# The sum over heads of each pair's first batch: one VectorE reduction in place of three GpSimd additions

### What is the reference?

```python
def xattn(x, context, Wq, Wkv, Wout, bout):           # x, context: (64, 64, 256)
    q = einsum('oc,bcn->bon', Wq, x)                   # 8 heads x 64
    k, v = split(einsum('oc,bcm->bom', Wkv, context))
    attn = softmax(einsum('bhdi,bhdj->bhij', q, k))    # 256 x 256 per head
    out = einsum('bhij,bhdj->bhid', attn, v)           # then heads joined to 512 rows
    return einsum('oc,bcn->bon', Wout, out) + bout[None, :, None]

def ffn(x):                                            # tokens of 256, 704 inner
    return (silu(x @ gate_w.T * gate_s) * (x @ up_w.T * up_s)) @ down_w.T * down_s

x = x + xattn(layernorm(x), ctx)
x = x + ffn(layernorm(x))
```

### Which lines change?

The additions of batch a leave GpSimd's list. VectorE's list gets one entry, `total:a@6`, between `h_lo:0@7` and `eps@1`: a reduction over the head axis of `heads`, seen through a rearranged view in which heads are innermost (a stride of 64 values), straight into `yT`. Batch b keeps its three additions. The waits on the finished sum name `total` for batch a and `sum` for batch b.

```diff
--- before.py
+++ after.py
@@ -51,12 +51,12 @@
 """)
 DVE_ORDER = orders("""
     g_lo:b@5 nmr2@7 rsum:0a@6 norm:0a@6 stats@1 k_lo:a@4 g_lo:a@4 mean@1 xt_lo@7 max:2a@4 max:3a@4 k_lo:b@4
-    gate:0@7 nmr@2 gate:1@7 up:1@7 up:0@7 rsum:0b@6 h_lo:1@7 norm:0b@6 h_lo:0@7 eps@1 rsum:1b@6 norm:1b@6 max:3b@4
+    gate:0@7 nmr@2 gate:1@7 up:1@7 up:0@7 rsum:0b@6 h_lo:1@7 norm:0b@6 h_lo:0@7 total:a@6 eps@1 rsum:1b@6 norm:1b@6 max:3b@4
     max:2b@4 max:0a@4 max:1a@4 finish@7 max:1b@4 x2@6 stats2@6 rsum:1a@5 mean2@6 norm:1a@5 eps2@6 max:0b@4
 """)
 POOL_ORDER = orders("""
     x_lo@4 p_lo:1a@6 p_lo:0a@6 rstd2@7 p_lo:3b@6 p_lo:1b@6 p_lo:0b@6 c_lo@3 rstd@2 p_lo:2b@6 p_lo:3a@5 p_lo:2a@5
-    sum:0a@6 sum:1a@6 sum:2a@6 sum:0b@6 sum:1b@6 sum:2b@6
+    sum:0b@6 sum:1b@6 sum:2b@6
 """)
 SP_ORDER = orders("""
     move_lo:b@4 load_pair@6 move_hi:a@4 store@7 move@3 load_x@0 load_c@1 move_lo:a@3 move_hi:b@3
@@ -294,6 +294,10 @@
 
         def batches_of(pr):
             return [At(pr.g, 4, 2 * pr.off + odd, NB) for odd in range(2)]
+
+
+        SUMMED = {"a": "total", "b": "sum"}
+        LAST_SUM = {"a": 0, "b": 2}
 
 
         READER = {"mx": ("max", lambda k, i: 2 * k + i), "av": ("norm", lambda k, i: k), "k": ("k_lo", lambda k, i: 0),
@@ -549,7 +553,7 @@
             def y_rows(pr, k, where):
                 dst = bank(int(where[1]))
                 for e in batches_of(pr):
-                    pe.wait_ge(done["sum"], count("sum", e, 2))
+                    pe.wait_ge(done[SUMMED[whose(e)]], count(SUMMED[whose(e)], e, LAST_SUM[whose(e)]))
                 for it in range(IT):
                     last = nc.tensor.transpose(dst[:, it * P:(it + 1) * P],
                                                yT[:, pr.off % 2, it].rearrange("p b c -> p (b c)"), ident[:])
@@ -772,9 +776,15 @@
             def normalise(e, hg):
                 dve.wait_ge(done["rsum"], count("rsum", e, hg))
                 if hg == first("norm", e):
-                    wait(dve, done["sum"], count("sum", e.back(2), 2))
+                    wait(dve, done[SUMMED[whose(e)]], count(SUMMED[whose(e)], e.back(2), LAST_SUM[whose(e)]))
                 V.tensor_tensor(heads[:, e.off % 2, :, hg * HG:(hg + 1) * HG, :], weighted(e, hg)[:, :, :, 0:D],
                                 rsum[:, e.off % 2, hg].to_broadcast([P, IT, HG, D]), ALU.mult).then_inc(done["norm"], 1)
+
+            def head_total(e, k):
+                dve.wait_ge(done["norm"], count("norm", e, final("norm", e, range(2))))
+                wait(dve, done["yt"], count("yt", pair_of(e).back(2)))
+                V.tensor_reduce(yT[:, e.off // 2 % 2, :, e.off % 2, :], heads[:, e.off % 2].rearrange("p t h d -> p t d h"),
+                                AX_X, ALU.add).then_inc(done["total"], 1)
 
             def k_rest(e, k):
                 dve.wait_ge(done["k_hi"], count("k_hi", e))
@@ -870,7 +880,7 @@
                 V.scalar_tensor_tensor(out=y_out[:, slot, :], in0=in_bank("down", pr)[:, 0:N], scalar=1.0 / SC,
                                        in1=x2[:, slot, :], op0=ALU.mult, op1=ALU.add).then_inc(done["finish"], 1)
 
-            does = {"max": max_reduce, "rsum": row_sums, "norm": normalise, "k_lo": k_rest, "h_lo": h_rest,
+            does = {"max": max_reduce, "rsum": row_sums, "norm": normalise, "total": head_total, "k_lo": k_rest, "h_lo": h_rest,
                     "g_lo": g_rest, "stats": ln_stats, "mean": ln_mean, "eps": ln_eps, "nmr": ln_shift, "x2": residual,
                     "stats2": ln2_stats, "mean2": ln2_mean, "eps2": ln2_eps, "nmr2": ln2_shift, "xt_lo": xt_rest,
                     "gate": silu_gate, "up": times_up, "finish": finish}
```

### What did one profiled run look like?

One profiled execution on the slowest core, in us unless ns is written; L12 is line 12 of the kernel. 1 busy time (PEld: TensorE's weight loads), 2 busy tenths in 40 slices (PEclk: granted clock), 3 DMA queues, 4 the chain that ended last, 5 costly groups with the idle time before them and its releaser, 6 DMA issues.

```text
span 946.8 us, 32623 instructions
## 1 busy us (share of the span) xinstructions
PE 862.8 (91%) x12458; PEld 680.7 (72%) x12458; DVE 753.4 (80%) x1280; ACT 764.6 (81%) x1035; POOL 767.9 (81%) x584
## 2 busy tenths in 40 slices
PE   3678999999999999999999999999999999999984
PEld 3356777777777777777777777777777777777773
DVE  5767888888888888888888888888888888888652
ACT  2387898888888988888899888888988888889841
POOL 1137888988888899888888988888889888888990
PEclk9989999999999999999999999999999999999996
DMA  6433332334333323333432333333323333332100
GB/s 168 104 82 85 100 90 78 85 94 104 79 97 102 80 69 89 101 88 87 102 100 66 80 91 101 82 94 102 80 72 90 96 92 85 99 94 75 32 14 12
DMA packets 68134, 81.40 MB, mean 86 GB/s; under 512 B 13104, under 2 KB 43184, under 8 KB 68080
## 3 DMA queue, kind: packets, MB, share of 16 engines
q1 hardware_dynamic: 68080, 80.65, 33.0%
HBM read 15.60 MB, written 4.19 MB: 21 GB/s over the span
## 4 chain that ended last, share of the span: by engine, by line
POOL 25%; issue 24%; ACT 18%; PE 16%; DVE 14%; SPq 1%; POOLq 1%; DMA 1%; ACTq 0%; DVEq 0%
POOL p_lo L925 19%; ACT p_f L628 6%; ACT p_hi L608 5%; DVE nmax L760 4%; POOL heads L940 4%; PE duo L489 3%; PE duo L501 3%; ACT kk_hi L608 3%; PE duo L490 3%; PE duo L586 2%; DVE heads L776 2%; DVE duo L846 1%; ACT late L691 1%; PE duo L575 1%; DVE late L838 1%
## 5 line engine op out<-in xcount | busy, mean ns | idle before, releaser
L925 POOL TENSOR_TENSOR p_lo<-p_f,p_hi 128x1024 f16<-128x1024 f32 x256 | 540.9, 2135 | 82.2 <-ACT p_hi L608 82.2
L760 DVE TENSOR_REDUCE nmax<-duo 128x4 f32<-128x1024 f32 x256 | 303.4, 1218 | 38.9 <-PE duo L501 38.9
L628 ACT ACTIVATE p_f<-duo 128x1024 f32<-128x1024 f32 x256 | 252.5, 1028 | 88.2 <-PE duo L490 87.0
L608 ACT ACTIVATE p_hi<-p_f 128x1024 f16<-128x1024 f32 x256 | 259.8, 1057 | 0.0
L489 PE MATMUL duo<-xc,km 128*128 128x256 f16 x1024 | 240.4, 276 | 8.8 <-ACT p_f L628 7.7
L490 PE MATMUL duo<-xc,km 72*128 72x256 f16 x1024 | 240.0, 275 | 0.0
L519 PE MATMUL duo<-g_hi,p_hi 128*128 128x65 f16 x2048 | 196.5, 195 | 3.4 <-POOL p_lo L925 1.9
L521 PE MATMUL duo<-g_hi,p_lo 128*128 128x65 f16 x2048 | 196.6, 194 | 0.0
L520 PE MATMUL duo<-g_lo,p_hi 128*128 128x64 f16 x2048 | 196.4, 193 | 0.0
L519 PEld LDWEIGHTS duo<-g_hi,p_hi 128*128 128x128 f16 x2048 | 187.1, 98 | 6.7 <-issue 2.1
L520 PEld LDWEIGHTS duo<-g_lo,p_hi 128*128 128x128 f16 x2048 | 186.6, 99 | 0.8
(11 more groups left out here) (92 smaller groups left out, 1471.9 us busy)
## 6 DMA issues: line engine op xcount, KB each, us to landing
km<-kk_hi SPq DMA_DIRECT2D x128, 256.0 KB, 3.7
km<-kk_lo SPq DMA_DIRECT2D x128, 128.0 KB, 2.3
xc<-stage SPq DMA_DIRECT2D x64, 96.0 KB, 2.2
x_in<-in_x_dram SPq DMA_DIRECT2D x32, 128.0 KB, 2.1
c_in<-in_ctx_dram SPq DMA_DIRECT2D x32, 128.0 KB, 2.1
xc<-stage SPq DMA_DIRECT2D x64, 64.0 KB, 2.0
x_pair<-in_x_dram SPq DMA_DIRECT2D x32, 128.0 KB, 2.1
out_dram<-late SPq DMA_DIRECT2D x32, 128.0 KB, 1.7
```

Source lines behind the costliest of these rows:

```text
L608: return nc.scalar.activation(o, i, ACT.Copy)
L628: nc.scalar.activation(p_f[:, e.off % 2, u].rearrange("p h n -> p (h n)"), in_bank("s", e, u), ACT.Exp).then_inc(done["exp"], 1)
L760: V.tensor_reduce(nmax[:, e.off % 2, it, 4 * odd:4 * odd + 4], in_bank("mx", e, it, odd).rearrange("p (h n) -> p h n", n=N), AX_X, ALU.max ...
L925: G.tensor_tensor(row(p_lo[:, e.off % 2, u]), row(p_f[:, e.off % 2, u]), row(p_hi[:, e.off % 2, u]), ALU.subtract).then_inc(done["p_lo"], 1)
```

### How fast was the old version?

| | |
|---|---|
| time, median of 3 runs | 948.03 us (946.45 to 948.59) |
| profiled execution | 948.64 us, span 946.8 us |
| TensorE matmul busy | 862.8 us, 91% |
| GpSimd busy | 767.9 us, 81% |
| ScalarE busy | 764.6 us, 81% |
| VectorE busy | 753.4 us, 80% |
| `p_lo` on GpSimd (L925), 256 | 540.9 us, mean 2135 ns |
| maxima on VectorE (L760), 256 | 303.4 us, mean 1218 ns |
| additions of heads on GpSimd (L940, 128x512 and 128x256), 128 | 127.7 us, mean 998 ns |
| normalisation on VectorE (L776), 128 | 88.5 us, mean 692 ns |
| shares of the chain that ended last | GpSimd 25%, issue 24%, ScalarE 18%, TensorE 16%, VectorE 14% |

### What was expected?

A loop of VectorE, TensorE and ScalarE waiting on each other was taken to bind, not one engine. GpSimd's gain counted nothing; 32 pairs x 0.7 us = 22 us slower gave 970 us, 8 times in 10 between 956 and 984.

### What happened to the run time?

The edit cost 7.5% of the run time.

The kernel with the change takes 1019.44 us (median of 4, 1014.08 to 1021.28) against 948.25 us before (median of 4): a ratio of 1.0752, 95% interval 1.0734 to 1.077. That is 71 us more, 2.2 us for each of the 32 pairs, where 22 us in all was forecast. The profiled execution took 1021.28 us with a span of 1019.5 us.

What follows compares the result with a forecast made beforehand.

Steps and rivals of the forecast that it cites:

- GpSimd's relief is worth nothing: GpSimd's additions: losing about 2.6 us per pair gains at most 1.0 us, and the later normalisation takes that away.
- GpSimd's 25% share of the chain: Rival: GpSimd's row binds and waits absorb TensorE's late scores; up to 0.5 us per pair back, 932 us; faster: chance 0.06.
- A VectorE reduction ahead of that normalisation: Second batch's last normalisation ends near 472.15 instead of 471.01 us; scores 0.9 us late, second exponential and what follows 0.7.
- The 0.3 us that TensorE had in hand: Scores start 0.3 us after the normalisation; with it ending near 472.15 they start near 472.2, 0.9 us later.
- The further 0.2 us: At ScalarE's second exponential: scores 0.9 us late, but this begins near 473.3 instead of 472.6, only 0.7 us late.
- The reduction takes about 1.15 us: VectorE's added reduction over 1024 values per partition, priced from two reductions of that size taking 2.35 us.
- a slower strided reduction: High end of the range, 984 us: VectorE's reduction over strided values takes longer than the one over PSUM.
- TensorE just shifts, at its full speed: TensorE's next maxima and the FFN products follow 0.7 us later per pair, with nothing giving it back: 22 us.

### Why was the prediction wrong: the direction held, the size was a third?

The kernel lost 71 us. The main cause is that VectorE's reduction, 1.89 us long, stands ahead of the normalisation that frees the PSUM tile for TensorE's next scores: it makes every period 1.5 us longer at full clock, 49 of the 71 us. The other 22 us are TensorE's clock, halved during the longer wait in some periods.

**GpSimd's relief is worth nothing: right.** The prediction held that GpSimd waits for the second batch's last normalisation anyway. With the three additions gone and the reduction cut to one head of eight (0.28 us), the kernel took 947.54 us, a ratio of 0.9997 (0.9982 to 1.0011). GpSimd's 25% share of the chain that ended last was no sign that it bound.

**A VectorE reduction ahead of that normalisation delays TensorE's scores, ScalarE's exponentials and all that follows: right, and the main cause.** With the reduction inserted and GpSimd's additions all kept, the kernel took 1015.08 us against 1019.44 us with the whole change. In the changed kernel the normalisation ends 1.80 us later, the scores start 1.54 us later, and the period grows by the same 1.5 us, from 27.3 to 28.8 us. The 0.3 us that TensorE had in hand between normalisation and scores was given back, as forecast. The further 0.2 us that the prediction took off between these scores and TensorE's next maxima, at ScalarE's second exponential, was hardly there: the next maxima's products start 1.53 us later, and in the kernel that reduces adjacent values 0.78 us later behind scores 0.86 us late. With the same reduction placed behind the normalisation the kernel took 975.82 us. That is still 28 us over the kernel before, by another release: the FFN's last products wait 0.52 us for VectorE's second maximum, which the reduction pushes back.

**The reduction takes about 1.15 us: wrong, it took 1.89 us.** The price was read from the maxima, reductions of the same 1024 values (1218 ns), but these read neighbours and the new one reads values 64 apart. Over adjacent values in the same place it took 1208 ns, and the kernel 976.99 us. So the mechanism with about its assumed size came out at +28.5 us, near the 22 us forecast (0.84 us per period, where 0.7 was forecast), and the reduction's time, for its stride, is the mis-sized term. The prediction did name a slower strided reduction as its high end, but gave it 14 us.

The Trainium skill, page "SBUF — State Buffer", section "Door 1: The DMA port swizzle", states that accesses pay a penalty each time they leave a line of 16 bytes. A stride of 64 float32 values leaves it at every access; the 1888 against 1208 ns agree in direction. No other stride was measured, so that the line is the cause is not shown.

**TensorE just shifts, at its full speed: wrong.** The prediction had no term for the clock. TensorE waits 0.71 us before the maxima, as before the change (0.73), and now 1.41 us before the scores too. In one period of three the granted clock falls to 0.50 (1.2 GHz) inside that second wait and stays there for about 6.8 us. Score products then take 0.42 in place of 0.27 us, and the period 31.2 in place of 28.8 us. With the products before the wait made twice, which leaves 0.53 us of it, the long periods were gone and the time was 997.88 us.

**The sum, from the measured kernels.** From 948.5 us (the kernel before, measured beside them) to 977.0 us: a reduction of 1.21 us ahead of the normalisation, 28.5 us. From 977.0 to 997.9 us: the stride, 0.68 us x 32 = 22 us, measured 20.9. From 997.9 to 1019.4 us: the lost clock, 21.5 us. The two profiled executions, with spans of 1019.5 and 996.0 us, show where it lies: seven long periods at a clock of 0.89 give 16.5 us, two at 0.94 give 2.0 us, and the last two, in which the pipeline drains, at 0.94 and 0.86, give 4.2 us, together 22.7 of the 23.5 us between the two. With the products made twice all of these ran at 1.00. Why the clock falls in one period of three, and in fewer with GpSimd's additions kept (five in the trace), though the wait is the same each time, stays open.

### What carries over to other kernels?

Before an instruction goes into an engine's fixed order, ask which release stands behind it: here a normalisation that frees a PSUM tile made each added microsecond, less 0.3 us, a microsecond of the period, while the 2.6 us of relief on GpSimd was worth nothing. Behind that normalisation the reduction cost less, but not nothing, because another release stands there. Take an instruction's price from rows with the same stride, not only the same size; a reduction over a rearranged view is a strided one. And when a change lengthens a wait of TensorE, price the clock that it may lose behind the wait as well: here that was three tenths of the loss.

### What did the runs show of the hardware?

- A VectorE float32 reduction of 128x1024 to 128x128 takes 1208 ns over adjacent values in SBUF and 1883 to 1898 ns over values 64 apart (1916 ns and 1.93 us in the two kernels in which it runs beside GpSimd's additions). The 1208 ns, 128 sums of eight, are close to the 1218 ns of the maxima over PSUM, four of 256 values; as memory and operation differ too, this does not show that the number of sums is free.
- With a wait of 1.41 us on TensorE, 1.6 us of work after one of 0.71 us, its clock fell to 0.50 in seven of the steady periods of the trace and stayed at 1.00 in the others. The same pair with waits of 0.70 and 0.73 us (the kernel without stride) left it at 1.00 in every steady period.
- A kernel with eight more matmuls per pair ran 21.6 us faster than without them: they left 0.53 of the 1.41 us of wait, and the clock stayed at 1.00 in every steady period.
